# A masked attention layer with layer norms on one core: the softmax's row sum moved from VectorE into four ScalarE exponentials

## The edit

The row maximum is written negated, and ScalarE takes it as the bias of the exponential, tile by tile: four activations of 128 x 64, each of which also accumulates its row sum. GpSimd's subtraction and VectorE's sum are gone. All four output tiles are made on GpSimd. The stages stand in another order in the loops of all four engines: the maximum is taken at the end of VectorE's pass, the root is two groups behind instead of one, GpSimd's output five instead of four. r, rstd and nmr have eight buffers instead of four, and the loop has one pass more.

```diff
@@ -12,7 +12,7 @@
 EPS = 1e-5
 SLOPE_E, SLOPE = 0.2, 0.01
 RING = 8
-FIRST, LAST = -4, GROUPS + 4
+FIRST, LAST = -4, GROUPS + 5
 
 
 def real(g):
@@ -70,7 +70,7 @@
         e_low = [sb(f"e_low{i}", [P, TG]) for i in range(2)]
         e_lk = [sb(f"e_lk{i}", [P, TG]) for i in range(2)]
         score = [sb(f"score{i}", [P, TG, BLK]) for i in range(2)]
-        smax = [sb(f"smax{i}", [P, TG]) for i in range(2)]
+        nmax = [sb(f"nmax{i}", [P, TG]) for i in range(2)]
         prob = [sb(f"prob{i}", [P, TG, BLK]) for i in range(2)]
         psum_ = [sb(f"probsum{i}", [P, TG]) for i in range(2)]
         pinv = [sb(f"probinv{i}", [P, TG]) for i in range(2)]
@@ -82,10 +82,10 @@
         var1 = [sb(f"var1_{i}", [P, TG]) for i in range(2)]
         var2 = [sb(f"var2_{i}", [P, TG]) for i in range(2)]
         lnv, y0 = ([sb(f"{n}{i}", [P, 2, TG]) for i in range(2)] for n in ("lnv", "y0_"))
-        rstd = [sb(f"rstd{i}", [P, 2, TG]) for i in range(4)]
-        nmr = [sb(f"nmr{i}", [P, TG]) for i in range(4)]
+        rstd = [sb(f"rstd{i}", [P, 2, TG]) for i in range(RING)]
+        nmr = [sb(f"nmr{i}", [P, TG]) for i in range(RING)]
         u = [sb(f"u{i}", [P, TG, F]) for i in range(4)]
-        r = [sb(f"r{i}", [P, TG, F]) for i in range(4)]
+        r = [sb(f"r{i}", [P, TG, F]) for i in range(RING)]
         stats = [sb(f"stats{i}", [P, TG, 6]) for i in range(2)]
         o = [sb(f"o{i}", [P, TG, F]) for i in range(RING)]
 
@@ -175,8 +175,7 @@
 
             def store(g):
                 if real(g):
-                    wait(sync, o_pool_made, g)
-                    wait(sync, o_act_made, g)
+                    wait(sync, o_made, g)
                     sync.dma_start(rows_of(out_flat, g), o[g % RING][:, :, :]).then_inc(stored[g % RING], 16)
 
             sync.dma_start(W_sb[:, :], W[:, :]).then_inc(wa_loaded, 16)
@@ -211,14 +210,9 @@
                 if real(g):
                     wait_dma(pool, adj_loaded, g, 2)
                     wait(pool, e_made, g)
+                    wait(pool, exp_made, g - 2)
                     pool.tensor_tensor(score[g % 2][:, :, :], at[g % RING][:, :, :],
                                        wide(e_lk[g % 2]), ALU.mult).then_inc(scaled, 1)
-
-            def shifted_scores(g):
-                if real(g):
-                    wait(pool, max_made, g)
-                    pool.tensor_tensor(score[g % 2][:, :, :], score[g % 2][:, :, :],
-                                       wide(smax[g % 2]), ALU.subtract).then_inc(shifted, 1)
 
             def residual(g):
                 if real(g):
@@ -230,20 +224,19 @@
                 if real(g):
                     wait(pool, nmr_made, g)
                     wait_dma(pool, stored, g - RING)
-                    for s in range(TG - 1):
-                        last = pool.tensor_scalar(o[g % RING][:, s, :], r[g % 4][:, s, :],
-                                                  rstd[(g + 1) % 4][:, 1, s:s + 1], nmr[g % 4][:, s:s + 1],
+                    for s in range(TG):
+                        last = pool.tensor_scalar(o[g % RING][:, s, :], r[g % RING][:, s, :],
+                                                  rstd[(g + 1) % RING][:, 1, s:s + 1], nmr[g % RING][:, s:s + 1],
                                                   op0=ALU.mult, op1=ALU.add)
-                    last.then_inc(o_pool_made, 1)
+                    last.then_inc(o_made, 1)
 
             for n in range(FIRST, LAST):
-                shifted_scores(n + 2)
-                normalised(n - 4)
-                if n == 0:
-                    pool.wait_ge(b_loaded, 32)
-                residual(n)
+                normalised(n - 5)
                 scores(n + 3)
                 probabilities(n + 2)
+                if n == 1:
+                    pool.wait_ge(b_loaded, 32)
+                residual(n - 1)
 
         @block.vector
         def _(dve):
@@ -303,18 +296,12 @@
             def maxima(g):
                 if real(g):
                     wait(dve, scaled, g)
-                    V.tensor_reduce(smax[g % 2][:, :], score[g % 2][:, :, :], op=ALU.max,
-                                    axis=AX.X).then_inc(max_made, 1)
-
-            def exp_sums(g):
+                    V.tensor_reduce(nmax[g % 2][:, :], score[g % 2][:, :, :], op=ALU.max,
+                                    axis=AX.X, negate=True).then_inc(max_made, 1)
+
+            def inverses(g):
                 if real(g):
                     wait(dve, exp_made, g)
-                    V.tensor_reduce(psum_[g % 2][:, :], prob[g % 2][:, :, :], op=ALU.add,
-                                    axis=AX.X).then_inc(sum_made, 1)
-
-            def inverses(g):
-                if real(g):
-                    wait(dve, sum_made, g)
                     V.reciprocal(pinv[g % 2][:, :], psum_[g % 2][:, :]).then_inc(inv_made, 1)
 
 
@@ -352,13 +339,13 @@
                 if real(g) or real(g - 1):
                     k = norms(g)
                     wait(dve, corr_made, g)
-                    V.scalar_tensor_tensor(rstd[g % 4][:, k, :], pair(corr_ps[g % 2])[:, k, :], 1.5,
+                    V.scalar_tensor_tensor(rstd[g % RING][:, k, :], pair(corr_ps[g % 2])[:, k, :], 1.5,
                                            y0[g % 2][:, k, :], op0=ALU.add, op1=ALU.mult).then_inc(rstd_made, 1)
 
             def mean_times_rstd(g):
                 if real(g):
                     wait(dve, rstd_made, g + 1)
-                    V.scalar_tensor_tensor(nmr[g % 4][:, :], stat(g + 1, 0)[:, 1, :], -1.0, rstd[(g + 1) % 4][:, 1, :],
+                    V.scalar_tensor_tensor(nmr[g % RING][:, :], stat(g + 1, 0)[:, 1, :], -1.0, rstd[(g + 1) % RING][:, 1, :],
                                            op0=ALU.mult, op1=ALU.mult).then_inc(nmr_made, 1)
 
             def scaled_z(g):
@@ -366,22 +353,21 @@
                     wait(dve, rstd_made, g)
                     for s in range(TG):
                         last = V.scalar_tensor_tensor(z_ps[g % 3][:, s, :], z_ps[g % 3][:, s, :],
-                                                      rstd[g % 4][:, 0, s:s + 1], g_bc[:, :], op0=ALU.mult, op1=ALU.mult)
+                                                      rstd[g % RING][:, 0, s:s + 1], g_bc[:, :], op0=ALU.mult, op1=ALU.mult)
                     last.then_inc(t_made, 1)
 
             def r_sum(g):
                 if real(g):
                     wait(dve, t_made, g)
                     wait(dve, u_made, g)
-                    wait(dve, o_pool_made, g - 4)
-                    wait(dve, o_act_made, g - 4)
-                    V.tensor_tensor(r[g % 4][:, :, :], z_ps[g % 3][:, :, :], u[g % 4][:, :, :], ALU.add).then_inc(r_made, 1)
+                    wait(dve, o_made, g - RING)
+                    V.tensor_tensor(r[g % RING][:, :, :], z_ps[g % 3][:, :, :], u[g % 4][:, :, :], ALU.add).then_inc(r_made, 1)
 
             def statistics(g):
                 if real(g):
                     wait(dve, r_made, g)
                     for s in range(TG):
-                        last = V.bn_stats(stats[g % 2][:, s, :], r[g % 4][:, s, :])
+                        last = V.bn_stats(stats[g % 2][:, s, :], r[g % RING][:, s, :])
                     last.then_inc(stats_made, 1)
 
             def mean_variance(g):
@@ -392,24 +378,23 @@
                     last.then_inc(mv_made, 1)
 
             for n in range(FIRST, LAST):
+                inverses(n + 2)
+                second_variance(n - 2)
                 first_variance(n - 1)
-                second_variance(n - 2)
-                exp_sums(n + 2)
-                maxima(n + 3)
+                e_sums(n + 4, (0, 1))
                 newton_1(n - 1)
-                inverses(n + 2)
+                e_sums(n + 4, (2, 3))
                 newton_2(n - 1)
-                e_sums(n + 4, (0, 1))
                 newton_3(n - 1)
+                low_e(n + 4)
                 if n == 1:
                     dve.wait_ge(b_loaded, 32)
                 scaled_z(n - 1)
-                e_sums(n + 4, (2, 3))
+                leaky_e(n + 4)
                 r_sum(n - 1)
                 mean_times_rstd(n - 2)
-                low_e(n + 4)
                 statistics(n - 1)
-                leaky_e(n + 4)
+                maxima(n + 4)
                 mean_variance(n - 1)
                 if n == -4:
                     centre(0, W_sb, Wc, Wc_made)
@@ -433,8 +418,11 @@
 
             def exponentials(g):
                 if real(g):
-                    wait(act, shifted, g)
-                    S.activation(prob[g % 2][:, :, :], score[g % 2][:, :, :], ACT.Exp).then_inc(exp_made, 1)
+                    wait(act, max_made, g)
+                    for s in range(TG):
+                        last = S.activation(prob[g % 2][:, s, :], score[g % 2][:, s, :], ACT.Exp,
+                                            bias=nmax[g % 2][:, s:s + 1], accum_out=psum_[g % 2][:, s:s + 1])
+                    last.then_inc(exp_made, 1)
 
             def prob_copy(g):
                 if real(g):
```

(33 more changed lines are left out.)

## The computation

```python
# x (8, 2048, 128), adj (8, 2048, 2048), float32; k = 64, C = N // k
Wh = h @ W
e = leaky(Whc @ a, 0.2)                        # one number per row
blocks = adj's diagonal blocks of 64 x 64      # (B, C, 64, 64)
scores = softmax(blocks * e[..., :, None], axis=-1)
out = einsum('bcij,bcjf->bcif', scores, Whc)
y = leaky(out @ W1 + b1, 0.01)
y = leaky(y @ W2 + b2, 0.01)
z = y @ W3 + b3 + out
z = layernorm(z) * ln_g + ln_b
return layernorm(x + z)
```

## Where the time went without the edit

| what | before |
|---|---|
| median of three runs | 203.84 us |
| profiled execution: time, span | 202.27 us, 200.5 us |
| VectorE (DVE) busy | 177.1 us, 88% |
| TensorE matmul (PE) busy | 171.8 us, 86% |
| ScalarE (ACT) busy | 160.9 us, 80% |
| GpSimd (POOL) busy | 140.9 us, 70% |
| chain that ended last | DVE 61%, issue 12%, POOL 7%, ACT 7% |
| one group to the next, steady stretch | 5.29 us (statistics L384 begin at 100.82, 106.11 and 111.40 us) |

### Its profile

The page is one execution under the profiler, slowest core; times in us unless marked ns, Lnnn a source line. Parts: engine busy times, 40 slices in busy tenths (PEclk is TensorE's granted clock), DMA queues, the critical chain, the costliest instruction groups (busy, mean ns, idle before and its releaser), DMA issues.

```text
span 200.5 us, 4437 instructions
## 1 busy us (share of the span) xinstructions
PE 171.8 (86%) x1005; PEld 124.7 (62%) x1005; DVE 177.1 (88%) x1045; ACT 160.9 (80%) x579; POOL 140.9 (70%) x236
## 2 busy tenths in 40 slices
PE   2635999999999999999999999999999999999400
PEld 1314777677666777666777766667766677677200
DVE  1768349999999999999999999999999999987871
ACT  0322489899999999999999999999999999999621
POOL 4244825588888888888888888888888888876322
PEclk9999999999999999999999999999999999999975
DMA  5599876687679656666576666666531111122113
GB/s 123 127 244 228 195 211 160 184 209 203 178 213 260 176 166 170 180 184 179 139 206 172 174 178 179 182 173 177 153 97 52 50 41 38 36 81 78 54 52 105
DMA packets 70074, 30.11 MB, mean 150 GB/s; under 512 B 20000, under 2 KB 70048, under 8 KB 70048
## 3 DMA queue, kind: packets, MB, share of 16 engines
q1 hardware_dynamic: 68752, 29.44, 55.1%
q10 hardware_dynamic: 1296, 0.40, 1.1%
HBM read 21.43 MB, written 8.39 MB: 149 GB/s over the span
## 4 chain that ended last, share of the span: by engine, by line
DVE 61%; issue 12%; POOL 7%; ACT 7%; PE 3%; SPq 3%; DMA 3%; DVEq 1%; ACTq 0%; POOLq 0%
DVE z_ps L368 12%; DVE stats L384 11%; DVE e_junk L287 10%; DVE r L378 8%; DVE own_ps L391 5%; POOL o L234 4%; DVE own_ps L287 4%; ACT y L491 3%; ACT lnv L483 3%; DMA xe<-in_x 3%; DVE own_ps L341 2%; DVE var L329 2%; DVE own_ps L348 2%; SPq L160 2%; POOL u L226 1%
## 5 line engine op out<-in xcount | busy, mean ns | idle before, releaser
L234 POOL TENSOR_SCALAR o<-r,rstd,nmr 128x128 f32<-128x128 f32 x96 | 42.1, 453 | 9.7 <-DVE nmr L361 9.7
L548 PEld LDWEIGHTS sx_ps<-pT,x 128*128 128x128 f32 x256 | 32.4, 195 | 18.2 <-issue 18.2
L573 PE MATMUL z_ps<-W3c,y 128*128 128x128 f32 x256 | 37.0, 288 | 6.1 <-ACT y L463 5.8
L567 PEld LDWEIGHTS z_ps<-Wc,sx 128*128 128x128 f32 x256 | 34.1, 194 | 11.9 <-issue 11.0
L226 POOL TENSOR_TENSOR u<-x,b_bc 128x512 f32<-128x512 f32 x32 | 40.7, 1273 | 0.0
L207 POOL TENSOR_TENSOR prob<-prob,probinv 128x256 f32<-128x256 f32 x32 | 19.7, 614 | 28.2 <-DVE probinv L318 28.2
L573 PEld LDWEIGHTS z_ps<-W3c,y 128*128 128x128 f32 x256 | 31.0, 191 | 12.6 <-ACT y L463 12.4
L368 DVE SCALAR_TENSOR_TENSOR z_ps<-z_ps,rstd,g_bc 128x128 f32<-128x128 f32 x128 | 36.3, 352 | 1.2
L287 DVE CUSTOM_DVE_ANT_0 e_junk<-xe,own_ps 128x128 f32<-128x128 f32 x128 | 33.5, 302 | 3.0 <-DMA xe<-in_x 3.0
L548 PE MATMUL sx_ps<-pT,x 128*128 128x128 f32 x256 | 34.7, 280 | 1.1 <-ACT pT L444 1.1
L471 ACT ACTIVATE sq_junk<-z_ps 128x128 f32<-128x128 f32 x128 | 33.7, 278 | 1.6 <-PE z_ps L573 1.4
(11 more groups left out here) (61 smaller groups left out, 248.0 us busy)
## 6 DMA issues: line engine op xcount, KB each, us to landing
xe<-in_x SPq DMA_DIRECT2D x64, 128.0 KB, 3.3
x<-in_x SPq DMA_DIRECT2D x32, 256.0 KB, 3.5
out<-o SPq DMA_DIRECT2D x32, 256.0 KB, 2.3
adj<-in_adj SPq DMA_DIRECT2D x64, 64.0 KB, 2.8
W_sb<-in_L_gnn_W ACTq DMA_DIRECT2D x3, 64.0 KB, 2.9
W_sb<-in_L_gnn_W SPq DMA_DIRECT2D x1, 64.0 KB, 2.4
b_bc<-in_L_gnn_b ACTq DMA_DIRECT2D x1, 64.0 KB, 4.2
b_bc<-in_L_gnn_ln_b ACTq DMA_DIRECT2D x1, 64.0 KB, 4.3
```

Source lines behind the costliest of these rows:

```text
L234: last = pool.tensor_scalar(o[g % RING][:, s, :], r[g % 4][:, s, :], rstd[(g + 1) % 4][:, 1, s:s + 1], nmr[g % 4][:, s:s + 1], op0=ALU.mul ...
L548: last = T.matmul(sx_ps[:, s * P:(s + 1) * P], xt[g % RING][:, s, :], pT[g % 2][:, s, :, :].rearrange("p t i -> p (t i)"), start=True, sto ...
L567: T.matmul(z_ps[g % 3][:, s, :], sx[g % 2][:, s * P:(s + 1) * P], Wc[:, :], start=False, stop=False)
L573: last = T.matmul(z_ps[g % 3][:, s, :], y2[g % 2][:, s * P:(s + 1) * P], W3c[:, :], start=False, stop=s == TG - 1)
```

## A guess before measuring

VectorE set the pace at 5.29 us a group; ScalarE was to become the limit at 5.2. 32 groups times minus 0.1 us is minus 3 us, plus 0.5 at the end, giving 201.3 us, between 196 and 209.

## Timing with the edit

The edit cost 1.6% of the run time.

The changed kernel takes 207.09 us (median of 4 runs, 206.45 to 207.18) against 203.51 us for the kernel before in the runs of the comparison: ratio 1.0165, 95% interval 1.0096 to 1.0233. It is slower, by 1.65% at the median, and the interval reaches past 2%; the forecast was 201.3 us.

What follows compares the result with a forecast made beforehand.

Steps and rivals of the forecast that it cites:

- VectorE's relief: VectorE: dropping the row sum saves some 0.33 us a group, letting it run near 4.95 us instead of 5.29.
- The price of the exponentials: ScalarE: one biased 64-column exponential takes 0.34 us, with its read 0.31 to 0.33 us; four take 1.3 us.
- ScalarE's pass of 5.2 us: ScalarE: 4.9 us a group plus net 0.6 makes 5.5; about 0.3 us freed makes it the limit at 5.2.
- the 0.3 us: ScalarE: new order parts second logarithm from root and ends the exponential's wait for GpSimd, freeing about 0.3 us a group.
- The 0.6 us: ScalarE: net addition a group, four exponentials at 1.3 us against 0.7 us for the old exponential and output tile.
- The fourth tile: End of the kernel: one GpSimd tile more adds 0.5 us.
- VectorE's loop: VectorE without the row sum, including its waits for the reciprocal root: about 5.05 us a group.
- the rival: ScalarE: accumulator reads don't overlap short exponentials, 0.43 us each, 5.6 us a group, 213 us; slower by over 2%: 0.25.

## Looking back

### Why the prediction was wrong

**The main cause.** The kernel took 207.09 us instead of 203.51; the forecast was 201.3. ScalarE became the limit, and its pass over a group, 5.36 us, is longer than VectorE's pass of 5.29 us was; the forecast had it at 5.2. From the last product of the first group to that of the last this costs 2.15 us. A second cost of 1.9 us falls once, at the end: in the new order a group's norm follows its products later. A fourth output tile on GpSimd adds 0.4 us. The profiled spans differ by these 4.4 us, the medians by 3.6.

**That VectorE's relief would count: it couldn't.** Without the row sum VectorE's own work was to fall by 0.33 us a group, to 4.95. Over seven periods from 80 us on it fell from 5.26 to 5.06 us of busy time a group, by 0.20. The gain turned into a wait for ScalarE's root (0.27 us in each group, at 105.59 us for one), since ScalarE needs 5.36.

**The price of the exponentials: right.** Four of them with their reads were put at 1.3 us and take 1.32 (105.46 to 106.78 us), because a read delays the next start by 0.09 us, not by its full 187 ns. A single activation with bias was put at 0.34 us and takes 334 ns. The Trainium skill, page "ScalarE: Activation LUTs", section "What ACT_TABLE_LOAD costs", gives about 280 + 0.833 N ns with a pointer as bias, which makes an estimate of 333 ns for 64 columns, and an overlap of about 93 ns between neighbours. The trace agrees with both: 334 ns, and four in 1.05 us where no read stands between them, so 0.24 us from start to start.

**ScalarE's pass of 5.2 us: the step that failed.** The forecast took ScalarE's busy time (4.9 us a group), added 0.6 for the exchanged operations, and took off 0.3 for waits that the new order would end. The last term was the mistake: busy time holds no waits, so there was nothing in it to take off. A pass does hold them, and stage by stage, start to start, it went from 5.29 to 5.36 us: exponentials 0.38 to 1.32, output tile 0.48 to nothing, the wait for the second variance 0.2 to nothing, logarithm and root 0.52 to 0.43, squares and the rest 0.1 less. Of the 5.36 us, 5.25 are busy (39.15 of 40).

The reasons given for the 0.3 us don't hold either. The second logarithm and the root were said to part; the root only moved from the end of one pass to the beginning of the next, and they still stand side by side, 0.31 us apart instead of 0.29. The exponential was said to wait for GpSimd no longer; before the change none of the fifteen exponentials between 60 and 140 us waited for it. What ended was the wait for the second variance, and with the 0.09 us at the root this comes to 0.3 us again, by luck, but out of 5.29 us and not out of 4.9.

The 0.6 us was too much. The exponential and the tile given up were put at 0.7 us, with 0.1 us of each overlapped; start to start they took 0.86, because the instruction behind the tile didn't overlap it. The net was 0.46, and this hid about half of the mistake. The error, 0.16 us in each of 31 steps, is 5 us. With the 1.9 us at the end it makes up the 6.9 us between the forecast's 2.5 us less and the 4.4 us more of the profiled spans; by the medians the forecast missed by 5.8.

**The end: half seen.** The fourth tile was counted (0.5 us, measured 0.4). The later norm wasn't. In the steady stretch the time from a group's second activation to its root was 5.06 us before (102.77 to 107.83) and is 6.91 now (103.79 to 110.70): the squares, and with them the logarithms and the root, now come after another group's root, first activation and copies as well. In a full pipeline this costs nothing by itself. At the end it does: one root serves the first norm of a group and the second norm of the group before. ScalarE squared the last products within 0.04 us of their end in both kernels, but then its second logarithm waited 2.21 us for VectorE's variance of the group before, 0.33 us before the change, and these 1.9 us are the delay. With the new operations in the old order of stages the last scaling followed the last product after 2.99 us, as before, against 4.86 us in the changed kernel.

**What was weighed against it.** With one output tile back on ScalarE the period grew from 5.36 to 5.74 us, by the whole 0.38 us of the tile (one run): ScalarE was full. With the accumulation left out it fell only to 5.20 us and the kernel took 202.4 us; with one exponential in place of the four, without row maximum and sum, it took 202.6 us, at the same 5.21 us. There a loop of TensorE and ScalarE binds that has no exponential in it: second activation, products with W3, first layer, first activation, copies, squares. So in this order even an exponential that costs nothing more would have brought 0.09 us a group, under 3 us, of which the end takes 2.3 back. What stood next in line was neither VectorE's loop, which the forecast had at 5.05 us, nor the rival, reads that don't overlap (213 us).

**The two halves of the change.** The new operations in the old order took 215.4 us with a period of 5.66 us. The new order of the stages, with its buffers, won back 8 us of the 12 that the operations cost, though it pays 1.9 us at the end: in a pass of ScalarE it took 0.2 us off the wait of a copy for TensorE, and 0.09 us off the logarithm and root. What the order would do with the old softmax wasn't tried. With the sum back on VectorE in the new order the kernel took 214.7 us, because a loop of VectorE and GpSimd that had 0.4 us to spare then bound at 5.71 us.

### What to carry to other kernels

Before work is moved from the busiest engine to the next one, write out the receiver's pass stage by stage, start to start, with its waits, and compare that sum with the donor's period. Waits that a new order will end come off the pass, never off the busy time. Here ScalarE, busy for 93% of 5.29 us, had 0.37 us free at the most, and the net addition was 0.46. Then look for the loops that leave out the moved work, through the fixed order of stages on two engines, since they cap the gain whatever the receiver does. A stage that moves later in a software pipeline can be free in the middle and still be paid at the end, as here: 1.85 us later in the middle, 1.9 us at the end.

### What the runs showed of the hardware

Splitting one exponential of 256 columns, 416 ns and 0.38 us to the next instruction, into four of 64 with bias and accumulation costs 1.32 us. Of the 0.94 us more, the four reads are 0.27 to 0.36 us: four exponentials without them are 1.05 us long, and a read delays the next activation by 0.09 us. The other 0.6 to 0.7 us go to the three further activations and the bias; no run parts the two. An output tile of 128 x 128 costs 0.38 us of a full ScalarE (0.48 us in the kernel before, where the exponential behind it didn't overlap) and 0.43 us of GpSimd (four in 1.74 us).
